# Half of a quarter's quadrant swaps issued from ScalarE's queue instead of SyncE's

**Profiler page.** How to read it: one execution, slowest core, us unless ns; L and a number is a source line. 1 busy time by engine, 2 the same in 40 slices (tenths; PEclk the granted TensorE clock), 3 DMA queues, 4 the chain that set the end, 5 groups by cost and what they waited for, 6 DMA issues and landing times.

```text
span 3464.9 us, 48138 instructions
## 1 busy us (share of the span) xinstructions
PE 3192.1 (92%) x13320; PEld 2245.5 (65%) x13320; DVE 2690.2 (78%) x3409; ACT 2262.8 (65%) x3785; POOL 1516.2 (44%) x1877
## 2 busy tenths in 40 slices
PE   6999998999899999899989999989998999999998
PEld 4777775555577777556567777655656777765554
DVE  6777777888777777788877777688887777768888
ACT  3676766666476667666657676666655767666664
POOL 1455554333246454533324555543332555554333
PEclk9999999999999999999999999999999999999999
DMA  2333230000323232000023333200013332320001
GB/s 77 76 72 73 70 73 5 0 0 9 99 69 75 67 75 69 1 0 0 30 84 71 72 72 73 61 0 0 0 37 84 72 72 70 72 57 0 0 0 49
DMA packets 303556, 163.29 MB, mean 47 GB/s; under 512 B 35554, under 2 KB 298338, under 8 KB 302946
## 3 DMA queue, kind: packets, MB, share of 16 engines
q1 hardware_dynamic: 302208, 161.88, 18.7%
q10 hardware_dynamic: 1250, 0.23, 0.0%
HBM read 19.37 MB, written 8.39 MB: 8 GB/s over the span
## 4 chain that ended last, share of the span: by engine, by line
PE 50%; DVE 19%; issue 15%; POOL 10%; ACT 4%; DVEq 1%; ACTq 0%; SPq 0%; POOLq 0%; DMA 0%
PE score_slot L486 12%; PE bank_pair L638 8%; PE score_slot L578 7%; DVE st L990 6%; POOL operands_r L1306 4%; PE bank_pair L522 4%; POOL work L1324 4%; PE bank_pair L524 3%; DVE st L1030 3%; PE bank_pair L523 3%; PE bank_pair L508 3%; PE bank_pair L648 3%; DVE operands_r L1100 2%; DVE acc L1093 2%; ACT work L761 2%
## 5 line engine op out<-in xcount | busy, mean ns | idle before, releaser
L1306 POOL TENSOR_TENSOR operands_r<-acc,operands_r 128x512 fp32r<-128x512 f32 x512 | 648.4, 1289 | 847.5 <-ACT operands_r L778 847.4
L486 PE MATMUL score_slot<-operands_r 128*128 128x512 f32 x3072 | 818.7, 404 | 38.9 <-DVE operands_r L936 25.1
L761 ACT ACTIVATE work<-score_slot,st 128x1024 f32<-128x1024 f32 x488 | 544.9, 1117 | 410.9 <-DVE st L990 404.1
L750 ACT ACTIVATE work<-score_slot,st 128x1024 f32<-128x1024 f32 x512 | 571.2, 1116 | 243.2 <-DVE st L1030 235.2
L1030 DVE TENSOR_REDUCE st<-score_slot 128x1 f32<-128x1024 f32 x496 | 598.6, 1212 | 135.3 <-PE score_slot L486 132.3
L990 DVE TENSOR_REDUCE st<-score_slot 128x1 f32<-128x1024 f32 x488 | 595.8, 1221 | 87.1 <-PE score_slot L578 75.1
L486 PEld LDWEIGHTS score_slot<-operands_r 128*128 128x128 f32 x3072 | 552.1, 189 | 163.9 <-DVE operands_r L936 33.5
L578 PE MATMUL score_slot<-operands_r 128*128 128x512 f32 x1952 | 618.3, 439 | 43.2 <-ACT work L761 29.9
L638 PE MATMUL bank_pair<-work,g_whole 128*128 128x512 f32 x1024 | 481.7, 595 | 34.9 <-POOL g_whole L1362 34.9
L578 PEld LDWEIGHTS score_slot<-operands_r 128*128 128x128 f32 x1952 | 351.8, 188 | 245.1 <-ACT work L761 96.0
L522 PE MATMUL bank_pair<-operands_r 128*128 128x512 f32 x1024 | 443.6, 433 | 63.4 <-POOL operands_r L1306 58.3
(11 more groups left out here) (152 smaller groups left out, 3602.8 us busy)
## 6 DMA issues: line engine op xcount, KB each, us to landing
acc<-work SPq DMA_DIRECT2D x2048, 64.0 KB, 2.0
work<-in_x SPq DMA_DIRECT2D x20, 512.0 KB, 6.9
x_residual<-in_x SPq DMA_DIRECT2D x4, 2048.0 KB, 7.7
out<-x_residual SPq DMA_DIRECT2D x16, 512.0 KB, 2.6
wk_sb<-wk_t ACTq DMA_DIRECT2D x1, 64.0 KB
setup_only<-wo_t ACTq DMA_DIRECT2D x1, 64.0 KB
setup_only<-wq_t SPq DMA_DIRECT2D x1, 64.0 KB
setup_only<-wv SPq DMA_DIRECT2D x1, 64.0 KB
```

What stands on the lines that cost most here:

```text
L486: ins = mm(s[:, c * N:(c + 1) * N], a[:, t * P:(t + 1) * P], kk[:, q * QW + c * N:q * QW + (c + 1) * N], start=first, stop=last)
L750: act.activation(dst, home.bank[:, :], ACT.Exp, bias=nm, accum_out=z).then_inc(home.s_free, 1)
L761: act.activation(f[:, q, t, :], home.bank[:, :], ACT.Exp, bias=nm1[:, q, t:t + 1], accum_out=z1[:, q, t:t + 1]).then_inc(home.s_free, 1)
L1306: pool.tensor_tensor(in_blocks(ptl[i]), swapped_tile(q, j), in_blocks(pth[i].bitcast(F32)), ALU.subtract).then_inc(s_lod["P"], 1)
```

**Old kernel.**

| | before |
|---|---|
| time, median of 3 | 3469.34 us |
| profiled execution, its own time | 3466.62 us |
| its span | 3464.9 us |
| TensorE busy | 3192.1 us (92%) |
| VectorE busy | 2690.2 us (78%) |
| ScalarE busy | 2262.8 us (65%) |
| GpSimd busy | 1516.2 us (44%) |
| transfers `acc<-work` (the swaps) | 2048, 64.0 KB each, 2.0 us from issue to landing |
| mean granted TensorE clock | 0.995 of full speed |

**Computes.**

```python
# layer 0, per image: C = 128 channels, L = 4096 positions
xn = group_norm(x, gamma, beta)                      # 32 groups
q, k, v = conv1x1(xn, wq, bq), conv1x1(xn, wk, bk), conv1x1(xn, wv, bv)
scores = einsum('ncl,ncm->nlm', q, k) / sqrt(C)      # 4096 x 4096
weights = softmax(scores, axis=-1)
x = x + conv1x1(einsum('nlm,ncm->ncl', weights, v), wo, bo)
# layer 1: theta, phi, g projections (64 channels), softmax of theta^T phi,
#          g times it, projection back, plus the residual
```

**Patch.** Eight of the sixteen swaps of each quarter, every second one of the list, are issued in a new step K of ScalarE. The step waits for the same semaphore as the one on SyncE, and stands after J5 (in quarter 1 after J4).

```diff
+SWAPS_SP, SWAPS_ACT = SWAPS[0::2], SWAPS[1::2]
 
-ACT_ORDER_0 = ("J4 J5 H0 E0 E1 J6 H1 J7 H2 E2 O E3 H3".split(),
-               "H0 J4 J5 E0 J6 J7 H1 E1 H2 E2 E3 O H3".split(),
-               "J4 H0 J5 J6 E0 J7 E1 H1 H2 E2 E3 Q H3 O Y".split(),
-               "J4 J5 H0 X J6 E0 J7 E1 H1 W0 H2 E2 O E3 W1 H3 W2".split(),
+ACT_ORDER_0 = ("J4 J5 K H0 E0 E1 J6 H1 J7 H2 E2 O E3 H3".split(),
+               "H0 J4 K J5 E0 J6 J7 H1 E1 H2 E2 E3 O H3".split(),
+               "J4 H0 J5 K J6 E0 J7 E1 H1 H2 E2 E3 Q H3 O Y".split(),
+               "J4 J5 K H0 X J6 E0 J7 E1 H1 W0 H2 E2 O E3 W1 H3 W2".split(),
                "J4 J5 J6 J7 O".split())
...
                 sp.wait_ge(s_tr, gi(NQ * NT, (q + 1) * NT))
-                for a, c in SWAPS:
+                for a, c in SWAPS_SP:
                     src = p0[q % 2][a * WROW:(a + 1) * WROW, :, JD * P + c * RUN:JD * P + (c + 1) * RUN]
                     sp.dma_start(swapped[q % 2][c * WROW:(c + 1) * WROW, :, a, :], src).then_inc(s_ex[q % 2], 16)
...
+                def swap_blocks(q):
+                    act.wait_ge(s_tr, gi(NQ * NT, (q + 1) * NT))
+                    for a, c in SWAPS_ACT:
+                        src = p0[q % 2][a * WROW:(a + 1) * WROW, :, JD * P + c * RUN:JD * P + (c + 1) * RUN]
+                        act.dma_start(swapped[q % 2][c * WROW:(c + 1) * WROW, :, a, :], src).then_inc(s_ex[q % 2], 16)
...
+                        elif kind == "K":
+                            swap_blocks(q)
```

**Forecast.** TensorE was taken to bound layer 0; a delay of 2.7 us in each of 128 quarters adds 345 us to 3469 us, less a little for quarters with more slack, giving 3800 us, range 3620 to 3960 us.

**Effect.** The kernel now needs 15.7% more time.

The changed kernel takes 4011.02 us (median of four runs, 4001.94 to 4026.47) against 3468.25 us for the kernel before (median of four runs, one more than in the table above). The ratio is 1.1572, with a 95% interval of 1.1533 to 1.161: slower by 543 us. The prediction said 3800 us with a range up to 3960, so the direction was right and the size too small.

The account below looks back on a forecast made before the run.

Parts of the forecast that it names:

- What bounds layer 0: Layer 0: TensorE is the bound, busy 226.8 of 240 us, with only 0.8 us of idle time a quarter.
- No gain from earlier swaps: SyncE's queue: sixteen issues take 9.6 of 14.7 us, data is wanted only at the next quarter's J4; sooner gains nothing.
- The price of an issue on ScalarE: ScalarE's stream: eight issues at SyncE's 0.60 us, 4.8 us a quarter, some 0.5 us of it under the copy before.
- The wait that this puts on TensorE: Third score tile: E0 delayed by 4.3 us, less 1.6 us of slack, holds TensorE 2.7 us; 345 us over 128 quarters.
- The upper bound: The two queues, issuing together, slow each other further: 4000 us or more.
- The way to the other side: ScalarE's 4.5 us of idle time a quarter swallows the issues wholly: time stays at 3469 us; chance within 0.2%, 0.05.

**Why the prediction held in direction and fell short in size.**

**What bounds layer 0: right.** The prediction took TensorE as the bound of layer 0, with 0.8 us of idle time in each of the 128 quarters (a quarter is the work on 512 rows by 1024 columns of scores), and so no room to win back what it loses. Across the change 542.8 us of span came as 350.6 us more idle and 192.2 us more busy time of TensorE.

**No gain from earlier swaps: right.** The prediction held that halving SyncE's queue of transfers saves nothing. In the kernel before, ScalarE waited only 3.6 us in the whole run for swapped data, so there was nothing to save. Landing took a median of 2.0 us before and 2.1 us after. With eight transfers still on SyncE and ScalarE's eight sent one at a time, the kernel was no faster than before either, 3473.63 us. The Trainium skill says the same in "DMA: Bandwidth & Descriptors", section "Issuing engines are not separate DMA queues": starting transfers from several engines saves only the time that it takes to start them. The trace agrees, with 2.0 and 2.1 us from issue to landing: the transfers land no sooner for having two issuers.

**The price of an issue on ScalarE: right.** It was taken as SyncE's 0.60 us, and it measured 0.627 us in the block, 5.0 instead of 4.8 us a quarter. One support that the prediction gave it does not hold: it read two loads of ScalarE's start, 0.39 and 0.70 us, as one alone and one beside SyncE's issues. In the trace SyncE was issuing from 2.34 to 4.20 us as well, and ScalarE's four issues in that stretch took 0.37 to 0.52 us; they are other transfers of other shapes.

**The wait that this puts on TensorE: right for the quarter it was read from, and by luck for the sum.** The prediction delayed the quarter's first exponential, which frees the place for TensorE's third score tile, by 4.3 us, took off 1.6 us of slack, and got 2.7 us a quarter for 128 quarters, 345 us. In the quarter of that kind ScalarE stood still for 4.25 us and the score tile waited 2.63 us. TensorE's idle time grew by 350.6 us, 2.74 us a quarter. But the four kinds of quarter differ. In one group of them the waits grew by 4.1, 1.6, 2.6 and 2.3 us, from quarter 0 to 3, and it is the mean of these that comes out near 2.7 us. In quarter 0 the path is another one, too: the copy of the first block that TensorE transposed stands behind the issues as well, and the first product with v waited 4.08 us for the low part made from it.

**The missing term: TensorE's clock.** This is the step that failed. The sum priced each matmul as before. But in the changed kernel TensorE's granted clock falls from 2.4 to 1.2 GHz at three places in every group of four quarters looked at, once to 0.51 of full speed over 7 us after a wait of 4.08 us. The same 13320 matmuls took 192.2 us more: 345 + 192 = 537 us, against 543 measured. That this is a cost of its own was shown by giving TensorE matmuls in those waits whose results nobody uses: the clock rose from 0.94 to 0.982, and the time fell from 4011 to 3896 us, though 1344 matmuls were added. That shows at least 115 us; that nearly all of the 192 us are the clock's is argued from the busy times. With four issues in the block instead of eight the clock stayed at 0.994, the matmuls took only 12.9 us more than before, and the loss was 88 us, not half of 543. The Trainium skill, "TensorE: Matmul & The Clock Gate", section "What's actually happening", describes the throttled state as the default and activity as what releases it; the trace agrees as far as it goes: the clock fell only behind waits of TensorE (0.51 of full speed over 292 to 299 us) and was back at 1.00 after it had worked on for some microseconds (299 to 309 us).

**The upper bound.** The prediction saw a way to 4000 us, but by another mechanism: the two queues slowing each other. The time came out there, yet that mechanism carries little. With SyncE's eight transfers left out the kernel still took 3958 us, so about 53 us go with them, and 34 us of these are TensorE's busy time, not a wait for the queues.

**The way to the other side.** It was named as ScalarE's 4.5 us of idle time a quarter swallowing the issues. In the block it did not, as the block stands in front of what TensorE waits for. But it is what happens when the same eight issues are sent one at a time behind copies and exponentials: 3473.63 us, 0.28% over before. The idle time was real, 74 of 240 us; only the placing kept it from being used.

**The main cause.** Eight issues in a row hold ScalarE's stream for 5 us at the head of each quarter, in front of the exponential or copy that TensorE needs next. With ScalarE only waiting at that place and issuing nothing, the kernel took 3466.95 us, no more than before. With the eight issues sent one at a time it took 5 to 10 us more than before, and with them in one block 543 us more. Of these about two thirds are TensorE's longer waits. At least 115 us are the slower clock behind those waits.

**What to carry to other kernels.**

Count a transfer's issue as time of the engine that issues it, here 0.6 us each, and ask of each place what stands behind it: behind an activation already sent it runs in its shadow, in a block it is a stall of its full length. If a change makes a fully busy TensorE wait longer, look at the granted clock after the wait too: here it added 192 us to 351 us of idle time. Halving a block that sits before a critical step can save far more than half: here four issues instead of eight cost 88 instead of 543 us, as the slack takes its share first and the clock hardly fell.

**What the runs showed of the hardware.**

- An issue on ScalarE's queue runs beside an activation that was sent before it: one began 0.01 us after the copy, and 1024 such issues, spread out, cost 5 to 10 us in all.
- More TensorE work made the kernel faster: 1344 matmuls added in waits, 115 us less.
- After the same wait of 2.63 us TensorE's granted clock stayed at 1.00 in the changed kernel and fell to 0.50 in the one with work added to its other waits. It also fell to 0.50 after several scattered waits of at most 1.47 us.
- An issue took a median of 0.627 us in a block beside SyncE's, 0.622 us in a block alone, and 0.593 us when the issues were spread.
